# Looked-up waves of the steady blocks cut into four pieces of two places, in steps 8 to 15 of the block before

## What was changed

A hot wave of blocks 2 to 7 (waves 0 and 1) is cut into four pieces of two places each, one piece a step, where it had two pieces of four places. All other hot waves keep two pieces. From block 1 on a hot wave of the next block may start at step 8, where wave 0 could start at step 15 and wave 1 at step 18, so that in blocks 1 to 6 wave 0 lies in steps 8 to 11 and wave 1 in steps 12 to 15. Waves still share bank H in order: a cold wave that falls due during the pieces is placed in front of the first piece or, in the step of the last one, behind it. The third wave of block 4 may also start in block 3.

```diff
--- before.py
+++ after.py
@@ -179,6 +179,11 @@
 HEAD = [("turn", 0, 0), ("turn", 0, 1), ("hot", 0, 0), ("hot", 0, 1), ("turn", 0, 2)]
 
 LANDED, PER_STEP = 12, 2.4
+
+
+def pieces(n, i):
+
+    return 4 if n > 1 and i < 2 else 2
 
 
 def items():
@@ -196,18 +201,23 @@
             due["turn", *a] = (min(due["turn", *a][0], due["turn", *b][0] - 1), due["turn", *a][1])
     for n, i in hots:
         due["hot", n, i] = (n * NS + need(HOT[i]) - 1, 0)
-    half = None
+    for a, b in reversed(list(zip(hots, hots[1:]))):
+        due["hot", *a] = (min(due["hot", *a][0], due["hot", *b][0] - pieces(*b)), 0)
+    begun = []
     for s in range(NB * NS):
         n, w = divmod(s, NS)
-        if half is not None:
-            at[s].append(("hot", *half, 1))
-            half = None
-        elif hots and due[("hot", *hots[0])][0] == s + 1:
-            half = hots.pop(0)
-            at[s].append(("hot", *half, 0))
+        if not begun and hots and due[("hot", *hots[0])][0] <= s + pieces(*hots[0]) - 1:
+            which = hots.pop(0)
+            begun = [("hot", *which, k) for k in range(pieces(*which))]
+            while turns and due[("turn", *turns[0])][0] < s + len(begun) - 1:
+                at[s].append(("turn", *turns.pop(0)))
+        if begun:
+            at[s].append(begun.pop(0))
         forced = bool(at[s])
         while turns and due[("turn", *turns[0])][0] <= s:
-            at[s].append(("turn", *turns.pop(0)))
+            first = bool(at[s]) and at[s][-1][0] == "hot" and at[s][-1][3] == 0
+            assert first or not begun
+            at[s].insert(len(at[s]) - first, ("turn", *turns.pop(0)))
             forced = True
         if forced:
             continue
@@ -218,14 +228,15 @@
         def hot_open(which):
             if which[0] == n:
                 return n > 0 or w >= 3
-            return w >= 8 + 4 * which[1] if n == 0 else w >= 15 + 3 * which[1]
-
-        turn_soon = turns and due[("turn", *turns[0])][0] <= s + 1
+            return w >= 8 + 4 * which[1] if n == 0 else w >= 8
+
+        turn_soon = turns and hots and due[("turn", *turns[0])][0] <= s + pieces(*hots[0]) - 2
         ready = turns and open_to(turns[0]) and due[("turn", *turns[0])][1] <= LANDED + PER_STEP * s
         hot_ok = hots and hots[0][0] <= n + 1 and hot_open(hots[0]) and not turn_soon
         if hot_ok:
-            half = hots.pop(0)
-            at[s].append(("hot", *half, 0))
+            which = hots.pop(0)
+            begun = [("hot", *which, k) for k in range(pieces(*which))]
+            at[s].append(begun.pop(0))
         elif ready:
             at[s].append(("turn", *turns.pop(0)))
     return at
@@ -245,10 +256,10 @@
 PASS = passes()
 
 
-def places(i, half):
-
-    mid = (PLACES[i] + 1) // 2
-    return range(mid) if half == 0 else range(mid, PLACES[i])
+def places(n, i, k):
+
+    cuts = [-(-PLACES[i] * a // pieces(n, i)) for a in range(pieces(n, i) + 1)]
+    return range(cuts[k], cuts[k + 1])
 
 
 def spans(i):
@@ -291,7 +302,7 @@
     if s < ROWS_STEPS:
         work += ROWS_WAIT
     for what, *which in ITEMS[s]:
-        work += TURNED if what == "turn" else PLACE * len(places(which[1], which[2]))
+        work += TURNED if what == "turn" else PLACE * len(places(*which))
     return work
 
 
@@ -304,8 +315,8 @@
     for s, step in enumerate(ITEMS):
         for what, *which in step:
             if what == "hot":
-                n, i, half = which
-                for t in places(i, half):
+                n, i, k = which
+                for t in places(n, i, k):
                     used[hot_slot(n, i, t)] = s
     at, v, behind = [-1] * len(used), 0, 0
     while v < len(used) and used[v] < 0:
@@ -574,13 +585,13 @@
                                          ident[:, :], start=True, stop=True, skip_group_check=True)
                 last.then_inc(s_turned, 1)
 
-            def look_up(n, i, half):
+            def look_up(n, i, k):
                 at = PASS["hot", n, i]
-                if half == 0 and at >= len(HEAD):
+                if k == 0 and at >= len(HEAD):
                     pe.wait_ge(s_free, at)
                     if n == 0:
                         pe.wait_ge(s_cast, len(casts))
-                for t in places(i, half):
+                for t in places(n, i, k):
                     v = hot_slot(n, i, t)
                     pe.wait_ge(s_hot, v + 1)
                     for part in range(3):
@@ -682,8 +693,8 @@
                 if what == "turn":
                     turn(*which)
                 elif len(which) == 2:
-                    look_up(*which, 0)
-                    look_up(*which, 1)
+                    for k in range(pieces(*which)):
+                        look_up(*which, k)
                 else:
                     look_up(*which)
 
@@ -789,7 +800,7 @@
                 for w in range(NS):
                     pn, pw = (n, w - 1) if w > 0 else (n - 1, NS - 1)
                     for what, *which in ITEMS[n * NS + w]:
-                        if what == "turn" or which[2] == 1:
+                        if what == "turn" or which[2] == pieces(*which[:2]) - 1:
                             save_cols(what, *which[:2])
                     if (n, w) == (0, 1):
                         cast(*casts[8])
```

## The computation

```python
e = stack([tbl_f[ids[:, f]] for f in range(40)], axis=1)      # 2048 x 40 x 32, fp32
z = einsum('bpd,pde,bpe->bp', e[:, i], M, e[:, j])            # the 780 pairs i < j
h = concatenate([z, dense_ctx], axis=1)                       # 796
h = maximum(h @ W_top1 + b_top1, 0)                           # 512
h = maximum(h @ W_top2 + b_top2, 0)                           # 256
y = h @ W_top3                                                # 1
```

## Where the time went without the edit

| what | value |
|---|---|
| time, median of 3 runs | 688.93 us (688.69 to 690.31) |
| profiled execution: its time, its span | 692.22 us, 690.4 us |
| TensorE (PE) busy | 648.3 us, 94% |
| VectorE (DVE) busy | 543.9 us, 79% |
| GpSimd (POOL) busy | 481.1 us, 70% |
| ScalarE (ACT) busy | 174.3 us, 25% |
| VectorE product, L866, mean of one | 1219 ns |
| VectorE one-hot, L835, mean of one | 461 ns |
| chain that ended last: PE, POOL, issue | 54%, 33%, 10% |
| PE waits for gathered rows, 95 to 305 us | 11.5 us in 5 waits, longest 3.2 us |

### One profiled run, no edit

One profiled execution on the slowest core, in us unless ns is written; L12 is line 12 of the kernel. 1 busy time (PEld: TensorE's weight loads), 2 busy tenths in 40 slices (PEclk: granted clock), 3 DMA queues, 4 the chain that ended last, 5 costly groups with the idle time before them and its releaser, 6 DMA issues.

```text
span 690.4 us, 31357 instructions
## 1 busy us (share of the span) xinstructions
PE 648.3 (94%) x14536; PEld 389.8 (56%) x14536; DVE 543.9 (79%) x602; ACT 174.3 (25%) x432; POOL 481.1 (70%) x510
## 2 busy tenths in 40 slices
PE   4678999889998999989999999999999999999998
PEld 3445555455654566545666556555665556555556
DVE  5657998589998689858899879878898777778870
ACT  4321124111241212321142211522134211522012
POOL 6877777777777777777777777777777777776000
PEclk9869999999999999999999999999999999999999
DMA  7382112111121111211012111211011111110000
GB/s 223 91 274 61 16 16 57 20 17 15 16 63 15 16 17 17 63 15 16 15 18 62 16 16 17 62 17 16 15 17 18 17 16 16 18 16 14 3 2 1
DMA packets 24035, 24.54 MB, mean 36 GB/s; under 512 B 11173, under 2 KB 21217, under 8 KB 23777
## 3 DMA queue, kind: packets, MB, share of 16 engines
q0 software_dynamic: 15872, 8.16, 8.6%
q1 hardware_dynamic: 7418, 13.87, 6.1%
q10 hardware_dynamic: 616, 0.51, 0.2%
HBM read 22.44 MB, written 0.06 MB: 33 GB/s over the span
## 4 chain that ended last, share of the span: by engine, by line
PE 54%; POOL 33%; issue 10%; ACT 1%; DMA 1%; ACTq 0%
POOL rows L543 33%; PE Y L614 18%; PE ZL L634 16%; PE ZL L660 11%; PE H L590 4%; PE H L573 3%; PE Y L669 1%; ACT xcols L742 1%; PE Y L678 1%; DMA idx<-ids 1%; PE H L669 0%; DMA rows<-tbl,idx 0%; PE ZL L640 0%; ACT z L755 0%; ACT y L763 0%
## 5 line engine op out<-in xcount | busy, mean ns | idle before, releaser
L543 POOL DMA_INDIRECT rows<-tbl,idx x496 | 479.6, 967 | 153.0 <-issue 150.6
L866 DVE TENSOR_TENSOR prod<-Y,xcols 128x1024 f32<-128x1024 f32 x352 | 414.1, 1219 | 104.0 <-PE Y L614 101.4
L614 PE MATMUL Y<-xcols,mats 32*64 32x256 f32 x6400 | 234.1, 390 | 5.2 <-ACT xcols L742 3.9
L634 PE MATMUL ZL<-prod,sel 128*32 128x256 f32 x3200 | 220.2, 387 | 0.5 <-ACT h L759 0.2
L614 PEld LDWEIGHTS Y<-xcols,mats 32*64 32x64 f32 x6400 | 137.0, 132 | 95.0 <-issue 72.6
L742 ACT ACTIVATE xcols<-H 32x256 f32<-32x256 f32 (+3 forms) x217 | 81.8, 377 | 279.3 <-PE H L573 243.9
L634 PEld LDWEIGHTS ZL<-prod,sel 128*32 128x32 f32 x3200 | 94.2, 110 | 76.7 <-issue 33.1
L660 PE MATMUL ZL<-z,w_sb 128*32 128x256 f32 x1568 | 107.1, 382 | 0.0
L755 ACT ACTIVATE z<-ZL 128x256 f32<-128x256 f32 x56 | 21.5, 385 | 208.0 <-PE ZL L660 187.2
L660 PEld LDWEIGHTS ZL<-z,w_sb 128*32 128x32 f32 x1568 | 53.6, 111 | 32.7 <-issue 1.2
L835 DVE TENSOR_SCALAR one<-idb,count 125x1024 bf16<-125x1024 f16 (+1 forms) x164 | 67.9, 461 | 0.0
(11 more groups left out here) (43 smaller groups left out, 124.5 us busy)
## 6 DMA issues: line engine op xcount, KB each, us to landing
rows<-tbl,idx POOLq DMA_INDIRECT x496, 2.4
idb<-ids_turned SPq DMA_DIRECT2D x8, 768.0 KB
w_sb<-w SPq DMA_DIRECT2D x1, 1792.0 KB
mats<-m_wide SPq DMA_DIRECT2D x1, 1152.0 KB, 7.5
mats<-m_wide SPq DMA_DIRECT2D x1, 960.0 KB
mats<-m_wide SPq DMA_DIRECT2D x1, 768.0 KB, 5.8
tab<-tbl SPq DMA_DIRECT2D x6, 112.0 KB
w_sb<-w SPq DMA_DIRECT2D x1, 512.0 KB
```

Of the source, the lines that this page charges most:

```text
L543: pool.indirect_dma_start(out=rows[:, slot, t, D * q:D * (q + 1)], out_offset=None, in_=tables[f], in_offset=bass.IndirectOffsetOnAxis(ap= ...
L614: last = pe.matmul(Y[2 * D * c:2 * D * (c + 1), bank, cols], mats[D * r:D * (r + 1), u * P + 2 * D * c:u * P + 2 * D * (c + 1)], xcols[D * ...
L634: last = pe.matmul(Z[D * q:D * (q + 1), :], sel[:, GF * (SPAN - 1 - o):GF * (SPAN - 1 - o) + 32], prod[:, (2 * s + bank_of(k, q) // 2) % P ...
L866: dve.tensor_tensor(prod[:, half, :, :].rearrange("p b (u c) -> p b u c", c=BLK), Y[:, pair:pair + 2, :].rearrange("p b (u c) -> p b u c", ...
```

## Timing with the edit

The kernel now needs 1.0% more time.

The changed kernel takes 698.38 us (median of 10 runs, 697.20 to 699.17). The kernel before, run again beside it, takes 691.21 us (10 runs, 688.69 to 692.57; its first three had the median 688.93). The ratio is 1.0105, 95% interval 1.0089 to 1.0121: slower by 1.05%, or 7.2 us. The forecast range of 693.0 to 698.0 us misses the median by 0.4 us. The forecast of slower held, and its shift was 6.9 us. Seventeen more runs of the kernel before, taken beside the experiments, have the median 690.08 us (688.09 to 693.17); the ratios of the experiments are taken to these.

The account below looks back on a forecast made before the run. GpSimd's gathers were taken to pace the kernel up to 305 us, TensorE from there on. 688.93 us plus four TensorE waits of 1.63 us (6.5 us, with pipeline drain about 7) gave 695.8 us, range 693.0 to 698.0 us.

Parts of the forecast that it names:

- this hole: Step 15, blocks 1 to 6: TensorE idles 1.63 us before the cold wave's transposes until ScalarE has emptied bank H.
- Four small pieces for two large ones: Lookups on TensorE in blocks 2 to 7: four pieces of half the size should cost the same in sum as two.
- a smoother schedule: TensorE behind 305 us: busy 77.12 of 77.50 us, about one block, so next to nothing idle is left to win.
- four of the six holes: Waits in blocks 1 and 2 end in later row waits, costing nothing; four behind 305 us cost 4 x 1.63 = 6.5 us.
- the base: Time of the kernel before that the forecast started from, 688.93 us.
- some pipeline drain: Extra time around the four waits behind 305 us, raising their 6.5 us to about 7 us.

## Review

### Why the prediction was right in its cause and missed its range

Two kinds of waves pass through the one PSUM bank H: a hot wave is looked up by TensorE, now in four pieces of two places each, and a cold wave is gathered by GpSimd and transposed by TensorE. ScalarE's copies empty the bank between two waves.

**The main cause is the one that was forecast.** The forecast was that a cold wave put behind the fourth piece, in the same step, must wait until ScalarE has emptied bank H, six times, and that nothing fills this hole. The changed kernel shows six new waits of TensorE for ScalarE's copies (7 waits, 11.4 us, where there was one of 1.63 us). With only the fourth piece moved one step earlier, so that it shared no step with the cold wave, the kernel took 690.74 us, 1.0006 times the kernel before (0.9988 to 1.0025), where the change as made took 698.38 us, 1.0105 times (1.0089 to 1.0121). The Trainium skill, Perfetto Trace Analysis, Optimizing Tensor Performance, wants independent groups of matmuls to rotate through PSUM banks, so that emptying one overlaps the next; this trace agrees, with 1.64 us idle wherever a cold wave follows the fourth piece in the one bank with nothing between them.

**Four small pieces for two large ones: no cost and no gain, as forecast.** A step with two places took 0.63 us more than one without; a step with four places had taken 1.29 us more. With pieces of four places and the shared step kept, the kernel took 698.69 us, 1.0117 times the kernel before (1.0092 to 1.0141): the loss doesn't need small pieces. Nor could a smoother schedule win much behind 305 us, since TensorE had 0.38 us of 77.50 idle in a block to begin with.

**Only four of the six holes count, as forecast.** Up to about 302 us the gathers set when TensorE can go on. With the holes of blocks 1 and 2 taken away and the other four left, the kernel took 698.17 us, as with all six, and TensorE waited 3.4 us longer for gathered rows, about the 3.3 us that those holes had taken.

**The step that failed is the base.** The forecast of 695.8 us is 688.93 us, the median of three runs, and about 6.9 us for the holes. Ten runs of the kernel before, those three among them, lay between 688.69 and 692.57 us, with the median at 691.21: the base was 2.3 us higher than the one used, against a measured shift of 7.2 us where 6.9 were forecast. Seventeen later runs gave 690.08 us, 1.2 us above the base used, so the size of this error is itself known only to about a microsecond. That the first three runs came out low was chance as far as the runs show. The profiled execution of the kernel before had itself taken 692.22 us, which was there to be read, and a range that took it in as a base would have reached beyond 699 us.

**The hole was sized slightly small.** The forecast took 1.63 us for one, 6.5 us for four, and "some pipeline drain" up to about 7 us; no row of the kernel before had shown that drain. The two steps concerned took 9.42 us with the hole and 7.60 us without, 1.82 us for a hole, and blocks 5 and 6 lost 1.75 us each: 7.0 to 7.3 us for four. The change as made stands 7.6 us above the kernel with the fourth piece moved (698.38 and 690.74 us).

**What the forecast left out: the clock behind the last wait for rows.** In the profiled execution of the kernel before TensorE waits 3.18 us for rows ahead of 304.87 us; in that of the changed kernel 1.30 us ahead of 304.00 us. Granted clock in the windows 300 to 306 and 306 to 312 us (the third number from the right), in the kernel before (TensorE alone) and in the changed kernel (all engines):

```profile
300.00:306.00 6.00, 2.82 (x64) 0.88 0.10 14
306.00:312.00 6.00, 6.00 (x120) 0.84 0.12 16
```

```profile
300.00:306.00 6.00, 4.70 (x112) 2.95 (x104) 4.49 (x4) 1.26 (x4) 4.53 (x5) 1.00 0.13 16
306.00:312.00 6.00, 6.00 (x160) 3.73 (x156) 4.28 (x6) 0.98 (x3) 4.48 (x6) 1.00 0.11 16
```

In the kernel before part of TensorE's work behind this wait runs at the lower level, 1.2 GHz, and the stretches average 0.88 and 0.84; in the changed kernel all of it has 2.4 GHz. From the start of the transposes to the next multiply the kernel before took 308.66 - 304.87 = 3.79 us, the changed one 306.30 - 304.00 = 2.30 us for the same work, so the profiled execution got 1.5 us back here. This closes the account of the two profiled executions. The changed kernel starts its multiply at 306.30 instead of 308.66 us, 2.36 us ahead; two holes of 1.82 us bring it to 1.3 us behind at the start of block 5 (442.87 against 441.58), and two more, 3.5 us, to 4.8 us behind at the start of block 7 (601.77 against 596.98). The spans differ by the same 4.8 us (695.2 and 690.4).

That the early holes spare the clock is not shown. The kernel without the holes of blocks 1 and 2 and the one without any of the six have the same schedule up to about 330 us, and yet the transposes of this step came like this in their profiled executions, the first line from the kernel without early holes, the second from the one without any:

```profile
304.38 0.83 PE L588 MATMUL H<-ident,rows 128*32 128x128 f32 x16 [1.92 <-DMA rows<-tbl,idx]
305.15 1.08 PE L588 MATMUL H<-ident,rows 128*32 128x128 f32 x16 [3.12 <-DMA rows<-tbl,idx]
```

So the length of this wait differs by 1.2 us between executions with nothing changed. Nor does the length alone decide on the clock. The wait of 1.92 us was followed by 0.82 in 306 to 312 us, while the kernel before has a longer one, of 2.48 us, with the same 16 transposes in 0.65 us behind it and 1.00 in 224 to 230 us:

```profile
224.07 0.65 PE L573 MATMUL H<-ident,rows 128*32 128x128 f32 x16 [2.48 <-DMA rows<-tbl,idx]
```

The Trainium skill, Perfetto Trace Analysis, Matmul Optimizations, says that the matmul engine scales its power with its use, so that matmuls should follow each other closely. The windows around 306 us agree with it, and the one from 224 to 230 us shows that a single wait need not lower the clock.

**What stays open.** The medians differ by 7.2 us, these two profiled executions by 4.8 us. The one of the kernel before (692.22 us) lay above the median of its kernel, the one of the changed kernel (697.03 us) below. If the early holes spared the clock in every run, the kernel without them should be slower by about 1.5 us, and it was not (698.17 against 698.38 us), though its mean granted clock was lower in the median of its runs (0.98 against 0.985). How often the clock falls behind the last wait in executions without a profile was not separated.

### What to carry to other kernels

Before moving work on a full in-order engine, look at who has to empty the buffer that two neighbours in the queue share: with one bank between them and nothing to do in between, each meeting costs the emptying engine's time (here 1.26 us for three copies, 1.64 us for four), however small the pieces are. With one set of sums, a part of the layers and a multiply between the two no wait was left; the sums and layers alone outlasted the four copies. Count such a hole only behind the last wait that something else sets, and take as the base of a forecast the spread of the kernel before and its profiled execution, not the median of three runs alone.

The Trainium skill, PSUM — Partial Sum Buffer, PSUM bank collisions raise a hardware error, states that two engines may touch different partition quadrants of one bank at once; a handover of bank H by quadrant was not tried here.

### What the runs showed of the hardware that was not expected

Ahead of the last step that waits for rows, a wait of 3.18 us in the kernel before was followed by a mean granted clock of 0.84 in 306 to 312 us, one of 3.12 us (the shared step gone everywhere) by 0.84, one of 1.92 us (the two early holes gone alone) by 0.82 and one of 1.30 us (the changed kernel) by 1.00. Elsewhere in the kernel before a wait of 2.48 us was followed by 1.00, so these waits do not order themselves by length. No fall of the clock was seen behind the waits of 1.64 us for ScalarE, spread one to a block: the changed kernel has 1.00 in all windows from 305 us to the end.

One of ScalarE's copies out of bank H took as long for few partitions as for many: in the changed kernel four copies of 32 x 256 took 1.53 us, 0.38 us each, and one of 128 x 256 took 0.38 us. Holes were seen behind waves of three and four copies (1.26 and 1.64 us); by an estimate from these rows, 0.38 us and the 0.11 us around it, a wave that left in one copy would make a hole of about 0.5 us. No run tried it.
